# Attention probabilities transposed per image on two halves of the array's rows, with PT copied per image side

**Trace summary.** One profiled execution on the slowest core, in us unless ns is written; L12 is line 12 of the kernel. 1 busy time (PEld: TensorE's weight loads), 2 busy tenths in 40 slices (PEclk: granted clock), 3 DMA queues, 4 the chain that ended last, 5 costly groups with the idle time before them and its releaser, 6 DMA issues.

```text
span 117.5 us, 4228 instructions
## 1 busy us (share of the span) xinstructions
PE 113.6 (97%) x1735; PEld 106.6 (91%) x1735; DVE 84.7 (72%) x219; ACT 66.6 (57%) x147; POOL 63.5 (54%) x91
## 2 busy tenths in 40 slices
PE   6999999999999999999999999999999999999990
PEld 6999998779868899999999999999999999999990
DVE  0859879659969657888887979787967888134282
ACT  4468844786326455767676766446230149975640
POOL 5100293899053565669876989846003046998000
PEclk9999999999999999999999999999999999999999
DMA  3999999997645520000000000000000000000014
GB/s 103 314 379 389 417 425 434 415 348 149 172 112 128 134 71 0 6 6 0 6 6 0 6 0 6 6 0 8 0 6 0 0 6 0 0 0 6 3 45 162
DMA packets 3947, 12.52 MB, mean 107 GB/s; under 512 B 914, under 2 KB 1545, under 8 KB 3416
## 3 DMA queue, kind: packets, MB, share of 16 engines
q1 hardware_dynamic: 3730, 11.78, 28.5%
q10 hardware_dynamic: 198, 0.47, 1.9%
HBM read 9.21 MB, written 0.61 MB: 84 GB/s over the span
## 4 chain that ended last, share of the span: by engine, by line
PE 96%; DVE 1%; issue 0%; DVEq 0%
PE bank L994 24%; PE bank L1070 12%; PE bank L903 12%; PE bank L866 10%; PE bank L1120 8%; PE bank L1135 8%; PE bank L1049 7%; PE bank L1032 5%; PE bank L1018 5%; PE bank L911 3%; PE bank L878 2%; DVE late L846 1%; PE bank L946 1%; PE bank L1085 0%; DVE ones L591 0%
## 5 line engine op out<-in xcount | busy, mean ns | idle before, releaser
L994 PE MATMUL bank<-xn_hi,wqk_hi 128*128 128x296 f32 x64 | 20.6, 321 | 0.0
L316 POOL TENSOR_TENSOR rs<-ve,power 128x1 f32<-128x1 f32 (+1 forms) x10 | 6.0, 605 | 26.2 <-DVE ve L637 26.2
L994 PE MATMUL bank<-xn_hi,wqk_lo 128*128 128x296 f32 x64 | 19.1, 299 | 0.0
L994 PE MATMUL bank<-xn_lo,wqk_hi 128*128 128x296 f32 x64 | 19.1, 299 | 0.0
L362 POOL TENSOR_TENSOR probs<-probs,rinv 128x296 f32<-128x296 f32 x16 | 12.6, 790 | 7.5 <-DVE rinv L779 7.1
L357 POOL TENSOR_TENSOR SM<-SM,top 128x296 f32<-128x296 f32 x16 | 10.6, 682 | 5.4 <-DVE top L768 5.4
L994 PEld LDWEIGHTS bank<-xn_hi,wqk_hi 128*128 128x128 f32 x64 | 12.0, 188 | 0.8 <-DVE xn_lo L675 0.2
L333 POOL TENSOR_TENSOR wqk_lo<-wqk_sb,wqk_hi 128x512 fp32r<-128x512 f32 x8 | 10.3, 1284 | 4.3 <-ACT wqk_hi L517 4.1
L498 ACT ACTIVATE z_hi<-bank,cols 128x296 fp32r<-128x296 f32 x16 | 7.3, 506 | 8.7 <-PE bank L1049 8.6
L994 PEld LDWEIGHTS bank<-xn_lo,wqk_hi 128*128 128x128 f32 x64 | 12.1, 189 | 0.0
L731 DVE TENSOR_SCALAR qk<-bank,cols 128x296 f32<-128x296 f32 x16 | 8.0, 502 | 5.6 <-PE bank L994 5.5
(11 more groups left out here) (93 smaller groups left out, 321.0 us busy)
## 6 DMA issues: line engine op xcount, KB each, us to landing
xw_sb<-in_xw SPq DMA_DIRECT2D x6, 424.0 KB, 6.0
w_sb<-in_w SPq DMA_DIRECT2D x2, 1024.0 KB, 12.2
wqk_sb<-in_wqk SPq DMA_DIRECT2D x1, 1536.0 KB, 17.3
Vc<-Vt SPq DMA_DIRECT2D x11, 128.0 KB
wv_sb<-in_wv SPq DMA_DIRECT2D x2, 512.0 KB, 7.6
wo_sb<-in_wo SPq DMA_DIRECT2D x1, 1024.0 KB, 21.2
wqk_sb<-in_wqk SPq DMA_DIRECT2D x1, 512.0 KB, 8.3
out<-late SPq DMA_DIRECT2D x4, 128.0 KB, 1.7
```

Of the source, the lines that this page charges most:

```text
L994: last = mm(J_BANK[half][:, 0:HALF], a[:, w], b[:, k, tok], start=(m == 0), stop=(m == len(terms) - 1))
```

**Starting point.**

| what | before |
|---|---|
| time, median of 3 runs | 119.45 us (119.37 to 119.95) |
| the profiled execution: its time, its span | 119.26 us, 117.5 us |
| busy share of the span: TensorE matmul / weight load | 97% / 91% |
| busy share: VectorE / ScalarE / GpSimd | 72% / 57% / 54% |
| share of TensorE in the chain that ended last | 96% |
| transposes of P (L1032): count, busy time, share of the chain | 64, 7.2 us, 5% |
| attention (L1049), scores (L1018): share of the chain | 7%, 5% |
| ScalarE's copies of PT (L504): count, busy time | 16, 5.9 us |
| granted TensorE clock over the span | full |

**Task.**

```python
attn_scores = jnp.einsum('bpih,bqih->bipq', q, k) / attn_scale
attn_scores = jnp.where(mask, attn_scores, IGNORE)        # mask is lower triangular, 37 x 37
attn_matrix = jax.nn.softmax(attn_scores, axis=-1)
z = jnp.einsum('bpih,biqp->bqih', v, attn_matrix)
out = jnp.einsum('idh,bqih->bqd', W_O, z) + b_O
```

**Change tried.** Each 37 x 37 image block of P that `scores` put on the upper or lower rows is now transposed with its neighbour block as one operand of 37 rows by 101 columns, against a 37 x 37 part of the identity: sixteen transposes per head pair in place of eight, on upper and lower 64 rows of the array in turn. Those of the upper rows go to one bank, those of the lower rows to another, at 37 columns each, and both heads share a bank. Both banks are complete at the end of the block. ScalarE copies PT by side, both heads in one copy.

```diff
-            def transposed(j, h):
-
-                act.wait_ge(t_done, 2 * j + h + 1)
-                act.activation(PT[0:ROWS, h, :].rearrange("p (b k) -> p b k", b=BLOCKS), blocks(T_BANK[h][0:ROWS, :]),
+            def transposed(j, side):
+
+                act.wait_ge(t_done, 2 * j + side + 1)
+                act.activation(PT[0:ROWS, :, :].rearrange("p h (k s q) -> p (h k) s q", k=4, s=2)[:, :, side, :],
+                               T_BANK[side][0:ROWS, 0:BLOCKS * SEQ].rearrange("p (b q) -> p b q", b=BLOCKS),
                                ACT.Copy).then_inc(pt_ready, 1)
...
             def probs_transposed(j):
+                if j:
+                    pe.wait_ge(pt_ready, 2 * j)
+                else:
+                    pe.wait_ge(v_ready, 2 * NT)
                 for h in range(2):
                     pe.wait_ge(p_ready, 2 * j + h + 1)
-                    if j:
-                        pe.wait_ge(pt_ready, 2 * j - 1 + h)
-                    else:
-                        pe.wait_ge(v_ready, 2 * NT)
                     for k in range(4):
-                        c = slice(128 * k, 128 * k + ROWS)
-                        last = nc.tensor.transpose(T_BANK[h][0:ROWS, c], P[j % 2][h][0:ROWS, c], ident[0:ROWS, 0:ROWS])
-                    last.then_inc(t_done, 1)
+                        c = slice((4 * h + k) * SEQ, (4 * h + k + 1) * SEQ)
+                        for side in range(2):
+                            of = slice(64 * side, 64 * side + SEQ)
+                            last = nc.tensor.transpose(T_BANK[side][0:ROWS, c], P[j % 2][h][of, 128 * k:128 * k + ROWS],
+                                                       ident[of, of])
+                            if h and k == 3:
+                                last.then_inc(t_done, 1)
```

More of the change, by code:

```diff
@@ L551, in _ @@
                         queries(j + 1, c)
-                for h in range(2):
+                for side in range(2):
                     if j >= 1:
-                        transposed(j - 1, h)
+                        transposed(j - 1, side)
                 for h in range(2):
```

**After the run.** Slower: a run takes 1.9% more time than it did.

| what | before | after |
|---|---|---|
| time, median | 119.70 us (119.37 to 120.08) | 121.96 us (121.35 to 122.67) |
| ratio to before, 95% interval | | 1.0191 (1.0152 to 1.0230) |
| span of the profiled execution | 117.5 us | 119.6 us |
| transposes of P: count, busy time | 64, 7.2 us | 128, 7.2 us |
| copies of PT by ScalarE: copies that waited for the transposes, total wait | 2, 2.4 us | 8, 5.1 us |

What follows compares the result with a forecast made beforehand. TensorE, busy 97% of the span, was taken to bound the kernel. A new block of 0.48 us for 0.65 us saves 0.17 us, eight times 1.4 us, giving 118.0 us, range 116.7 to 119.8 us.

Steps and rivals of the forecast that it cites:

- TensorE bounds this stretch, so what its blocks gain or lose reaches the end: At the transposes TensorE is busy 97% of the span, so time saved there should come off the end almost whole.
- ScalarE's copies, which now start only at the block's end, stayed hidden: Old copies end at 61.87 us, projection matmuls reach 62.8 us before attention needs them; wait hidden, narrowly at the last pair.
- Each of the sixteen transposes costs 24 to 30 ns: In each head pair's block, attention's and scores' 15 and 12 ns doubled, as only two parts overlap; sixteen make 0.38 to 0.48 us.
- its new block of 0.48 us: Likeliest new transpose block per head pair, against 0.65 us for the old: 0.17 us saved, eight times, 1.4 us.
- an upper end of 0.6 us: Sixteen transposes take up to 0.6 us if the weight load of 101 columns, nearly double attention's, is not hidden.
- Changing to parts of the array adds 0.08 us: Between last projection matmul and block: 0.22 us, as before attention, against 0.14 us before the old transposes, adds 0.08 us.
- The way to slower: Row halves do not overlap: 60 ns a transpose, block grows 0.39 us, eight times 3.1 us, to 122.6 us; slower 0.15.

**Why the prediction was wrong.**

The main cause: the new transposes use half of the array's rows and stand between full-array matmuls, so TensorE stops on the way in and again on the way out, and the transposes themselves give nothing back, since two of them take as long as one old one. Between the neighbouring projection matmuls a block took 0.79 us before and 1.06 us after: 0.09 us more at the way in, 0.16 us more at the way out, 0.02 us between. A single small row-tiled transpose added to each block of the old kernel made it 121.83 us (1.0193 times before, 1.0133 to 1.0254), as slow as the whole change with 121.96 us (1.0191 times before).

- **TensorE bounds this stretch, so what its blocks gain or lose reaches the end: right.** The blocks grew by 1.8 us together, the span by 2.1 us; the rest is about what the last head pair's scores took longer, 0.31 us, with one stop in the middle whose cause was not tested. ScalarE's copies, which now start only at the block's end, stayed hidden as forecast: in the block looked at they ended at 62.91 us where attention began at 63.92 us, and at the last pair at 86.62 us where it began at 87.07 us. With only the waits and signals of the change, the kernel took 119.54 us, ratio 0.9999.
- **Each of the sixteen transposes costs 24 to 30 ns, twice the pace of attention's and the scores' matmuls: wrong, and the first step that failed.** The forecast was 0.38 to 0.48 us for sixteen (and its new block of 0.48 us with 0.08 us for the change of parts took nearly the low end, 0.40 us). They started over 0.64 us, which with one more step of 0.09 us makes 0.73 us. A pair of transposes, one on each half, started every 0.09 us, as often as one old transpose. Attention's matmuls load 64 stationary columns and the scores' 37, these load 101, and the scaling left that out, although the prediction named it as an upper end of 0.6 us, itself too low. From the first transpose to the next projection matmul 0.83 us passed; with 37 stationary columns (every second image block left out) and the moving columns unchanged this fell to 0.41 us; with 64 moving columns for 37 it was 0.86 us. The old transposes also loaded 101 columns, half as many times, but with no second one beside them; so halving the number of rows doubled the loads, and the overlap of the two halves only paid that back: one load took 166 ns with 37 rows and 169 ns with 101, but 112 ns with 37 columns. The Trainium skill, in "TensorE: Matmul & The Clock Gate", section "LDWEIGHTS (loading the stationary operand)", states a load time in nanoseconds of the column count over 1.2, whatever the rows: an estimate of 84 ns for 101 columns. The traces agree, with 0.09 us from pair to pair at full clock, and with 54 ns between the loads of 101 and of 37 columns, for which the same rule gives an estimate of 53 ns.
- **Changing to parts of the array adds 0.08 us: right for the way in, which took 0.09 us more, but the way out was left out.** That was 0.16 us more, nearly twice the way in; with 37 stationary columns it was 0.10 us more, so 0.06 us of it went with the load of the last transposes. A row of the kernel before hinted at it: the pass after the scores began only at 58.74 us, 0.77 us after the scores' first matmul, and that whole stretch was read as the scores' own pace. The Trainium skill says in "TensorEngine Tiling (Array Packing)", section "Tiling Modes", that a change of the tiling mode drains the engine, while a change of tile within a mode does not. The traces agree: going from the full array to row halves and back cost the 0.09 and 0.16 us above, and inside the block, where the halves took turns, a pair followed every 0.09 us without a stop. One block follows the scores, which already work in parts of the array. There the way in took 0.12 us in place of 0.23 us, and the new form was the shorter one, 0.84 us against 0.89 us; whether the scores' parts and these halves are one mode, the profile does not show.
- **The way to slower was that the two halves would not overlap, with 122.6 us: the time came near that, but by another mechanism.** The halves did overlap, nearly completely, since two transposes started together every 0.09 us. The measured loss came from the edges, so that the nearness of 122.6 us to the measured 121.96 us is luck.

**What to carry to other kernels.**

Count a change between the full array and parts of it as a price per block, both ways (here about a quarter of a microsecond), and put row-tiled work next to other row-tiled work, or leave a short block on the full array. When an operand is split by rows, each part loads its stationary columns again: price a small matmul by those columns first, and take a pace from another matmul only if that has as many.

**What the runs showed of the hardware.**

- In row tiles, 1.7 times the moving columns (64 for 37) moved the stretch from the first transpose to the next projection matmul only from 0.83 to 0.86 us, and 0.37 times the stationary columns (37 for 101) halved it to 0.41 us.
- One weight load took as long for 37 rows as for 101: 166 and 169 ns with 101 columns. With 37 rows and 37 columns it took 112 ns.
- One transpose of 37 by 37 in a row tile, between full-array transposes, cost 0.32 us, of which some 0.23 us were the two changes.
- In the run with 37 stationary columns, whose blocks were 0.43 us shorter than the changed kernel's, TensorE twice stood in the middle of the scores, for 0.46 and 0.74 us, and once for less in the changed kernel, with no wait in the profile that explains it. These stops, and two more in the run with 64 moving columns, all ended 1.3 to 1.4 us after a 16 KB packet of instructions had landed. That the instructions came late was not tested; the cause is open.
